# Standardisation and wide second graph product in one block, column squares added in its first panel, six summed chunks of the first product on VectorE

**Profiler page.** How to read it: one execution, slowest core, us unless ns; L and a number is a source line. 1 busy time by engine, 2 the same in 40 slices (tenths; PEclk the granted TensorE clock), 3 DMA queues, 4 the chain that set the end, 5 groups by cost and what they waited for, 6 DMA issues and landing times. The chain is left out here.

```text
span 1973.6 us, 43344 instructions
## 1 busy us (share of the span) xinstructions
PE 1823.2 (92%) x13038; PEld 1752.9 (89%) x13038; DVE 1623.5 (82%) x4238; ACT 1361.6 (69%) x2750; POOL 952.9 (48%) x1711
## 2 busy tenths in 40 slices
PE   6899999829999999778999969999999999999997
PEld 4689999829999999767999958999999999999997
DVE  5788778639999999647666649999999999999996
ACT  5334455426666666345566548999999999999995
POOL 2000134535555555440000007777777777777774
PEclk9899999959999999988999989999999999999999
DMA  8775678238888888425666500000000000000002
GB/s 306 227 259 169 208 208 184 86 131 227 237 232 227 239 232 230 102 78 194 190 185 184 149 6 2 1 2 2 2 1 2 2 2 2 1 2 1 2 2 70
DMA packets 100976, 226.22 MB, mean 115 GB/s; under 512 B 21313, under 2 KB 51779, under 8 KB 92364
## 3 DMA queue, kind: packets, MB, share of 16 engines
q1 hardware_dynamic: 86220, 206.33, 33.1%
q0 software_dynamic: 14592, 17.91, 4.8%
HBM read 204.43 MB, written 19.75 MB: 114 GB/s over the span
## 5 line engine op out<-in xcount | busy, mean ns | idle before, releaser
L2334 PE MATMUL ffn_psH<-ffn_w2h,ffn_vTh 128*128 128x256 f32 x1320 | 392.9, 298 | 1.7 <-DVE ffn_u L2408 1.7
L2334 PE MATMUL ffn_psH<-ffn_w2h,ffn_vTl 128*128 128x256 f32 x1320 | 374.0, 283 | 0.0
L2334 PE MATMUL ffn_psH<-ffn_w2l,ffn_vTh 128*128 128x256 f32 x1320 | 373.5, 283 | 0.0
L2441 POOL TENSOR_SCALAR ffn_vn<-ffn_vn,ffn_rstd,ffn_shift 128x256 f32<-128x256 f32 x540 | 299.9, 560 | 20.5 <-issue 0.9
L2396 DVE BATCH_NORM_STATS2 ffn_stats<-ffn_vn 128x6 f32<-128x256 f32 x780 | 284.8, 407 | 25.0 <-ACT ffn_vn L2364 23.6
L2408 DVE SCALAR_TENSOR_TENSOR ffn_u<-ffn_th,ffn_psH 128x512 f32<-128x512 f32 x390 | 263.7, 676 | 3.3 <-ACT ffn_th L2361 3.3
L2334 PEld LDWEIGHTS ffn_psH<-ffn_w2h,ffn_vTh 128*128 128x128 f32 x1320 | 252.8, 191 | 2.8 <-DVE ffn_u L2408 2.0
L2334 PEld LDWEIGHTS ffn_psH<-ffn_w2l,ffn_vTh 128*128 128x128 f32 x1320 | 253.2, 192 | 0.8
L2334 PEld LDWEIGHTS ffn_psH<-ffn_w2h,ffn_vTl 128*128 128x128 f32 x1320 | 252.4, 191 | 0.0
L2364 ACT ACTIVATE ffn_vn<-ffn_u 128x512 f32<-128x512 f32 x390 | 248.5, 637 | 0.8 <-DVE ffn_u L2408 0.8
L2361 ACT ACTIVATE ffn_th<-ffn_psH 128x512 f32<-128x512 f32 x390 | 232.8, 597 | 2.7 <-PE ffn_psH L2297 2.7
(11 more groups left out here) (244 smaller groups left out, 5160.2 us busy)
## 6 DMA issues: line engine op xcount, KB each, us to landing
g_raw<-in_adjt SPq DMA_DIRECT2D x272, 384.0 KB, 4.3
moe_w1raw<-in_wall SPq DMA_DIRECT2D x33, 1024.0 KB
moe_w2raw<-in_wall SPq DMA_DIRECT2D x33, 1024.0 KB, 5.9
g_raw<-in_adjl SPq DMA_DIRECT2D x27, 256.0 KB, 2.7
moe_b<-in_eb SPq DMA_DIRECT2D x33, 128.0 KB
xn_rows<-rt_hn SPq DMA_DIRECT2D x8, 384.0 KB, 4.2
x_rows<-x SPq DMA_DIRECT2D x8, 384.0 KB, 4.8
out<-ffn_vn SPq DMA_DIRECT2D x12, 256.0 KB
```

What stands on the lines that cost most here:

```text
L2334: last = pe.matmul(psH[w % R][:, q * D:(q + 1) * D], a[:, w % R, q * KD + k, :], b[:, k, :], start=(k == 0 and j == 0), stop=(k == KD - 1 ...
L2441: last = pool.tensor_scalar(vn[:, t, :], vn[:, t, :], rstd[:, s:s + 1], shift[:, s:s + 1], ALU.mult, ALU.add)
```

**Starting point.**

| quantity | value |
|---|---|
| median of three runs | 1975.71 us |
| the profiled execution | 1975.35 us, span 1973.6 us |
| mean granted TensorE clock | 0.962 of full speed |
| TensorE busy | 1823.2 us (92%) |
| VectorE busy | 1623.5 us (82%) |
| ScalarE busy | 1361.6 us (69%) |
| GpSimd busy | 952.9 us (48%) |

**Reference program.**

```
# layer 0
A = adj + I;  dinv = sum(A, 1) ** -0.5
x = x + relu((dinv[:, None] * A * dinv[None, :]) @ (layernorm(x) @ W.T))
x = x + mixture_of_experts(layernorm(x))            # 8 experts, the best two of each row
# layer 1
A = adj + I;  dinv as above (0 where the degree is 0)
z = layernorm(x) @ W.T + b
z = (z - mean(z, axis=0)) / (std(z, axis=0, ddof=1) + 1e-6)   # the standardisation, per feature
x = x + (dinv[:, None] * A * dinv[None, :]) @ z               # the second graph product
h = layernorm(x)
for _ in range(30):                                           # the steps
    h = h + 0.01 * tanh(h);  h = h * sigmoid(h)
    h = layernorm(h) * ln_w + ln_b;  h = h @ W.T + b
x = x + h
```

**Modification.** Three things are changed; nothing is changed in the experts or in the 30 rounds.

1. `PE_SUMS` goes from (0, 0, 3, 3, 3, 2, 1, 1, 0) to (0, 0, 3, 3, 1, 0, 0, 0, 0): two chunks each in the panels 4 and 5, and one each in the panels 6 and 7, are added by VectorE.
2. Standardisation and second product share one block, `second_graph_block`. Up to the mean the instructions are the same. Then VectorE's list has, per group of two tiles, the centring, the scaling by dinv with rounding (`scale_z`), the remainder (`rest_of_z`) and the low parts of the contraction; ScalarE squares between its high parts, TensorE adds the squares (two buffers instead of three) after every second tile of panel 0. The factor 1/(std + 1e-6) isn't needed until the first eviction, where ScalarE applies it by feature. Panels are 512 wide: six, and one of 256. They come from new arrays `wide` and `narrow` that hold the same matrix in other order; `RING` = 8 chunks are loaded ahead, from the block's start on. `SPLITS` is 8. The identity is added to the diagonal part of the raw chunk, so that adding z after the turn-back goes; dinv and the addition to x are one VectorE instruction. The block is written out without a hardware loop. The normalised rows go into z's own tensor.
3. The weights of the steps are prepared inside the panels 1 and 2 of that block.

```diff
-        PE_SUMS = (0, 0, 3, 3, 3, 2, 1, 1, 0)
+        PE_SUMS = (0, 0, 3, 3, 1, 0, 0, 0, 0)
...
+        def centre(dve, k):
+            dve.tensor_tensor(z[:, group(k), :], z[:, group(k), :], mean[:].unsqueeze(1).broadcast_to([P, Q, D]),
+                              ALU.subtract).then_inc(zc_done, 1)
+            dve.wait_ge(zc_done, k + 1)
...
+        def square(act, k):
+            act.wait_ge(zc_done, k + 1)
+            if k >= 2:
+                act.wait_ge(var_mm, k - 1)
+            act.activation(sq[k % 2], z[:, group(k), :], ACT.Square).then_inc(sq_done, 1)
...
+            for n in range(PANELS * CHUNKS):
+                p, c, r = n // CHUNKS, n % CHUNKS, n % RING
+                if n >= RING:
+                    sp.wait_ge(lo_done, (n - RING + 1) * CT)
+                if width(p) == WIDE:
+                    sp.dma_start(raw[:, r, :], wide[n * P:(n + 1) * P, :]).then_inc(loaded[r], 16)
...
+            std_.scalar(act)
+            for m in range(END):
+                if m < NT and m % CT == 0:
+                    std_.square(act, m // CT)
+                if m < TURNS:
+                    split_high(m)
+                if ended(m, 6) is not None:
+                    evict(ended(m, 6))
...
+            def scale_z(t):
+                dve.tensor_scalar(sh[:, t, :], z[:, t, :], g.dinv1[:, t:t + 1], None, ALU.mult).then_inc(sh_done, 1)
+
+            def rest_of_z(t):
+                dve.wait_ge(sh_done, t + 1)
+                dve.scalar_tensor_tensor(out=sl[:, t, :], in0=z[:, t, :], scalar=g.dinv1[:, t:t + 1],
+                                         in1=sh[:, t, :].bitcast(F32), op0=ALU.mult, op1=ALU.subtract).then_inc(sl_done, 1)
...
+            def add_to_x(p):
+                dve.wait_ge(tr_done, p + 1)
+                for i, t in enumerate(tiles_of(p)):
+                    last = dve.scalar_tensor_tensor(out=g.x[:, t, :], in0=psT[:, i, :], scalar=g.dinv1[:, t:t + 1],
+                                                    in1=g.x[:, t, :], op0=ALU.mult, op1=ALU.add)
+                last.then_inc(x_done, 1)
...
+            for m in range(END):
+                if m + AHEAD in DIAGONAL:
+                    add_identity(m + AHEAD)
+                if m < TURNS:
+                    split_low(m)
+                if m % CT == 0 and m // CT + 1 < CHUNKS:
+                    centred(m // CT + 1)
+                if m == NT + 5:
+                    std_.sum_of_squares(dve)
+                if m == NT + 9:
+                    variance()
+                if m == NT + 11:
+                    column_scale()
+                if m == NT + 20:
+                    weights_first()
+                if m == NT + 25:
+                    weights_second()
+                if m == 2 * NT + 8:
+                    weights_rest()
...
+            std_.tensor(pe)
+            for m in range(END):
+                if m < TURNS:
+                    contract(m)
+                if m < NT and m % CT == 1:
+                    std_.add_squares(pe, m // CT)
+                if m == NT + 3:
+                    squares_by_feature()
+                if m == NT + 18:
+                    weight_sums()
+                if ended(m, 3) is not None:
+                    turn_back(ended(m, 3))
```

More of the change, by code:

```diff
@@ new lines, in second_graph_block @@
+        wt_in, lw_in, lb_in, b_in = weights
+        acc = [ps(f"g1_acc{b}", [P, KD, 512]) for b in range(2)]
+        psT = ps("g1_psT", [P, WT, D])
+        psM = ps("g1_psM", [P, 512])
+        psV = ps("g1_psV", [P, 512])
+        psW = psM
+        squares = sb("g1_squares", [1, D])
+        turned = [acc[0][:, 0, :], acc[0][:, 1, :], acc[1][:, 0, :]]
+        turned = [b.rearrange("p (q k n) -> p q k n", q=2, k=KD) for b in turned]
+        products = [acc[1][:, 1, :].rearrange("p (q n) -> p q n", q=2), psT[:, 0:2, :], psT[:, 2:4, :]]
@@ new lines, in second_graph_block @@
+        squared = [out_t[:, k, :].rearrange("p (q n) -> p q n", q=2) for k in range(2)]
+        std_ = Standardise(sb, sem, g, x_rows, w1, b1, z, squares, (turned, products, psM[:, 0:D]), (wlw, wt, squared))
+        loaded = [sem(f"chunk{r}") for r in range(RING)]
+        sh_done, sl_done = sem("sh"), sem("sl")
+        diag_done, hi_done, lo_done, mm_done = sem("diag"), sem("hi"), sem("lo"), sem("mm")
+        evicted, tr_done, x_done = sem("evicted"), sem("tr"), sem("x")
+        st_done, aggr_done, h_done = sem("stats"), sem("aggr"), sem("h")
@@ new lines, in width, with ended, item @@
+        def width(p):
+            return len(tiles_of(p)) * P
+        TURNS = PANELS * NT
+        END = TURNS + 24
+        DIAGONAL = [p * NT + t for p in range(PANELS) for t in tiles_of(p)]
+        AHEAD = 8
+        LATER = 9
+        def ended(m, after):
+            if m - after - LATER == NT:
+                return 0
+            p = (m - after) // NT - 1
+            return p if (m - after) % NT == 0 and 1 <= p < PANELS else None
+        def item(m):
+            return m // CT
+        block = ctx.enter_context(nc.Block())
@@ new lines, in centred @@
+            def centred(k):
+                std_.centre(dve, k)
+                for t in range(k * CT, k * CT + CT):
+                    scale_z(t)
+                for t in range(k * CT, k * CT + CT):
+                    rest_of_z(t)
+            dve.memset(half[:], 0.5).then_inc(half_done, 1)
+            std_.vector(dve)
+            centred(0)
+            for m in range(AHEAD):
+                if m in DIAGONAL:
+                    add_identity(m)
+            for m in range(END):
[17 more added lines that the diff above has]
+                    weights_rest()
+                if ended(m, 8) is not None:
+                    add_to_x(ended(m, 8))
+                if ended(m, 9) is not None:
+                    statistics(ended(m, 9))
+                if ended(m, 10) is not None:
+                    aggregate(ended(m, 10))
```

1026 lines of the change are left out of this document (325 added, 701 removed).

**Forecast.** TensorE was taken to pace first-sweep panels, VectorE close behind, and the second graph product, with idle stretches around that. Terms -6 - 20.3 + 9.4 - 1.6 - 10.9 = -29.4 gave 1946 us from 1975.35 + 0.4; eight-in-ten range 1936 to 1957.

**Outcome.** Faster: a run takes 1.5% less time than it did.

The changed kernel takes 1945.4 us (median of four runs, 1944.7 to 1950.9) against 1976.0 us of the kernel before (1974.9 to 1977.1) beside it. The ratio is 0.9851, with a 95% interval of 0.9832 to 0.9870, so it is 1.3 to 1.7% faster. The forecast was 1946.0.

The account below looks back on a forecast made before the run.

Parts of the forecast that it names:

- Term 2: Between mean and first contraction: a shorter VectorE chain, 3.8 us, lets the contraction start earlier, -20.3 us.
- Term 3: Contraction stage of the second graph product: 512-wide matmuls, squares, turn-backs, weight sums and low clock together, +9.4 us.
- rival C: Contraction stage: the 13.3 ns over the columns vanish at 512 columns, 12.4 us less, 1934 us; chance 0.08.
- jitter: First contraction panel: 1.0 us added because three limits stand within 5% of each other; bounds 0 and +9.
- the low clock: Start of the contractions: TensorE at 1.2 GHz for 5.7 us, losing 2.9 us.
- the loop: First contraction panel: cycle through two squares' buffers, low parts, centring and contraction, 7.2 us for two groups, 3.6 each.
- rival A: First contraction panel paced by the loop: a group takes 4.2 instead of 3.6 us, +8, 1954 us; chance 0.15.
- Rival D: Slower than before: TensorE at 1.2 GHz through the first contraction panel, +43.6, or 512-wide matmuls 258 ns; 1990 us; chance 0.04.
- Term 4: Tail after the last contraction: one form of two 256-wide operations replaces addition, scaling, addition, -1.6 us.
- term 5: Before the steps: weight preparation moves into panels 1 and 2, leaving a 1.2 us boundary, -10.9 us.
- Term 1: First sweep of the first graph product: six summed chunks go from TensorE to VectorE, -6 us, bounds -10.4 and +5.8.

Follow-up runs that it names:

- experiment 10: Changed kernel with identity, high and low parts of adjacency tiles 0 to 3 made before the mean: 1943.7 us.
- experiment 4: Changed kernel with three buffers for the squares instead of two: 1945.1 us.
- experiment 11: Changed kernel with eight more unused float32 matmuls of 256 columns filling TensorE's pause before the first contraction: 1943.1 us.
- experiment 6: Changed kernel with GpSimd summing the squares in the first panel, TensorE adding only the last group and the total: 1951.1 us.
- experiment 2: Kernel before with the new PE_SUMS table alone: 1968.0 us.
- experiment 1: Changed kernel with the old PE_SUMS table, so TensorE sums the six chunks again: 1953.0 us.
- experiment 8: Changed kernel with panel 4 keeping its three sums on TensorE, the other four of the six chunks on VectorE: 1945.3 us.
- experiment 9: Changed kernel with one chunk of panel 7 given back to TensorE: 1948.2 us.
- experiment 12: Changed kernel with experiment 8's table, experiment 10's early splits and four filling matmuls in TensorE's pause: 1939.3 us.

**Why the prediction was right, and where it was not.**

**Term 2 (-20.3)** was -20.2: the chain of VectorE instructions took 3.86 us for 3.8, and experiment 10 shortened it by the instructions it took away.

**Term 3 (+9.4)** was +10.3 by the trace (first to last contraction 254.4 against 244.1). The line through 256 and 384 columns holds at 512, 0.226 for 0.2267; rival C falls, and the rule of the Trainium skill that the prediction named, columns over 2.4 GHz plus about 2.5 ns, would give 0.2158. The page gives it for the isolated matmul, and beside it about 131 ns per matmul at 512 columns for a stream with weight loads; this stream, with a weight load for each matmul, agrees with neither. A group of the first panel took 3.64 us for 3.58, 0.8 us of the 1.0 I had put for jitter; the low clock lasted 6.4 us instead of 5.7, which is 0.3 us more; the rest of the miss of 0.9 us is not told apart. TensorE was the pace there: experiments 4 (the loop) and 11. But rival A was nearer than its 0.15 said: 1 us more of VectorE's remainders per group (experiment 6) cost 5.7 us at once. Rival D did not come up; the low clock ended 6.4 us after the first contraction (0.425 us from start to start until 893.9). The prediction priced that clock at 2.9 us; filling the pause gave 1.5 us of it (experiment 11).

**Term 4 (-1.6) and term 5 (-10.9)** came as worked out: the normalisation ends 6.4 us after the last contraction ends, 1.10 us are left to the steps, and putting the weights back cost 10.2 us. Two prices in these terms were put down without a row, 0.9 us for the scaling and addition in one instruction form (term 4) and 1.2 us for the boundary (term 5); they measured 0.88 and 1.10.

**Term 1 (-6)** was right in sign and too small: -10.0 us over the panels 4 to 8 in the profiles, 9.1 and 7.6 us in the medians of experiments 2 and 1. Its own parts add up to -6.7, not -6.6. Four steps of it failed.
- "In panel 4 VectorE goes from 16.2 to about 18.0 ... -1.2". Its busy time was 17.8 us as said, but the panel got 1.5 us longer. I compared busy times; the two additions stand in one place behind the remainders, and TensorE ran dry there for 2.1 us. About 0.5 us of the 1.5 goes with this wait and 0.9 with the lower clock behind it (experiment 8).
- "In the panels 5, 6 and 7 the row sums vanish ... 0.30 us" each. They vanish from panels 6, 7 and 8, and are worth 1.19 us a panel, not 0.9 (experiment 9): I had left out that the column products overlap better without them (12 in 1.26 us, where the mixed train took 2.43). A chunk is worth 1.09 us to TensorE, not 1.29.
- Panel 6 was taken to go as panel 7, with TensorE as the pace. TensorE's relief of 1.09 + 1.19 would leave 23.00 of its 25.28 us; 22.42 were measured, with VectorE busy for 22.02 of them and TensorE waiting for low parts.
- The clock was not in the sum. In panels 5 to 8 of the kernel before it fell to its lower level for some 3.3 us, behind the mixed train of column and row products; in panels 6 to 8 with column products alone it fell in no run here. In panel 7, where TensorE paces both kernels, this is a gain of 1.6 us. In panels 5 and 8 of the old table the fall comes and goes with the same instructions (experiment 1), so up to 3 us of the 10 are scatter.

That the mixed train makes the clock fall is not shown. Panel 4 has it in every profile and stays at 1.00 wherever it keeps its three sums, and in panel 2, with column products alone, the clock falls in every profile (granted 0.89), some 3 us behind them and behind a wait of TensorE of 1.94 us. The cause stays open.

That the total came out within 1 us is partly luck, since two misses lie on opposite sides: term 1 gained 1.6 to 4 us more than forecast, and term 3 cost 0.9 us more. -20.2 + 10.3 - 1.6 - 11.0 is -22.5, and the medians differ by 30.6, so upstream of the mean the runs of the median must have won some 7 to 8 us, against 6 forecast.

**What to carry to other kernels.**

Where one engine is busy all the time, count its instructions and take the distance between two starts; a line through two widths gave the third. Where two engines are within a few per cent of each other, compare not their busy times but what stands in a row ahead of the instruction that is waited for. Work moved to an idle engine is not free: here GpSimd's additions more than doubled the time of VectorE's remainders beside them. See first what the neighbour does at that moment.

**What was unexpected.**

- Beside a GpSimd instruction, two VectorE remainders went from 0.88 to 1.91 us and two scalings from 0.62 to 2.69. It is there before the mean as well: in experiment 10 four identity additions took 2.61 us next to GpSimd's sums, 0.89 elsewhere.
- The granted clock made unchanged instructions differ between executions: panel 3 took 22.7 us (clock 0.85) in the kernel before and 25.5 (0.73) in the profiled one of the changed kernel, 22.3 to 25.5 in the others, though none of them edits that panel. What decides it stays open.
- Behind 4.4 us without a matmul the clock was at its lower level from the first contraction on, for 6.4 us; behind 2.4 us it fell a microsecond into the contractions, for half as long (experiment 10); behind 0.91 and 0.65 us it stayed up (experiments 11 and 12).
